# Gathers of a token mixer's tail moved to every second step, and the sums behind them moved back

## The chip, the cores and the metric

The kernel runs on one core of one Trainium2 chip. That core has TensorE (PE in the profile), VectorE (DVE), ScalarE (ACT), GpSimd (POOL) and SyncE (SP), each with its own instruction stream, and 16 DMA engines. The metric is the device time of one execution in microseconds (us). Three runs of the kernel before gave 456.43, 461.09 and 456.13 us, a median of 456.43 us.

## The reference

```python
# x: (32, 128, 128), an LSTM over 128 steps of 32 rows, then a feed-forward layer with 8 experts, 2 chosen per token
def step(carry, xw_t):                      # 128 times, one after the other
    a = xw_t + prev_h @ Wh
    i, f, o = sigmoid(three quarters of a); g = tanh(last quarter)
    next_c = f * prev_c + i * g
    next_h = o * jnp.tanh(next_c)
normed = hidden * rsqrt(mean(hidden ** 2) + 1e-08) * norm_weight
shared = relu(normed @ sw1 + sb1) @ sw2 + sb2
probs = sigmoid(flat @ router_w.T); scores, idx = top_k(probs, 2)
w = scores / (sum(scores) + 1e-06)
routed = sum over the two chosen e of w_e * (relu(flat @ ew1[e] + eb1[e]) @ ew2[e] + eb2[e])
out = x + shared + routed                   # 4096 tokens of 128 values
```

## The kernel before

The 4096 tokens are 32 groups (g) of 128 tokens: a group is four LSTM steps of 32 rows. The groups form five chunks of 8, 6, 8, 8 and 2 groups (`CHUNKS`), numbered 0 to 4. When a chunk's groups have come out of the LSTM, the router places each of its tokens in two rows of a DRAM buffer `x_sorted` in which the rows of one expert stand together (POOL, L528, an indirect DMA for each of the two choices of a group). The buffer is then worked off in tiles of 128 rows, each with the weights of one expert. A tile is a **unit**, and up to four units are a **quad**. There are 131 units (u0 to u130), of which 32 are tiles of the shared expert.

The way of one unit:

- SP loads a quad turned (L472, a DMA transpose into one of three buffers `x_parts`). It waits until the buffer's quad of three before has been used.
- PE's first layer (L1053 to L1060) writes one of three PSUM banks `z_ps`. It waits until DVE has made the low half `h_lo` of the unit three before.
- ACT makes the high half `h_hi` (L565), DVE the low half `h_lo` (L854, from `z_ps` and `h_hi`).
- PE's second layer (L1081 to L1089) of a unit stands two steps behind its first. It waits for that unit's `h_lo`.
- When a quad is done, ACT scales it into a buffer inside `taken` (L571), and SP stores that to the DRAM buffer `eo_sorted` (L451). Quads of the shared expert are added to `x_all` by DVE instead (L860).

When a chunk's last quad has been stored, the results go back to the tokens. For each group g, POOL issues a **gather**: two indirect DMAs (L540), one for each of the two choices, into one of four buffers `got` inside `taken`. It waits for the chunk's stores, and for the sum of group g - 4, whose buffer it takes. DVE then adds the two gathered rows with their shares to `x_all`, the **sum** of a group (`final(g)`: L870 and L872, the first waiting for both DMAs of the gather), and SP writes `x_all[:, g]` out (L456), waiting for that sum.

No planner runs. The order is written out by numbers: all engines walk through the same loop `for s in range(PLAN.end)`, and the class `Plan` gives for each **step** s what stands there: `unit_at` (first layer), `second_at` (second layer, two steps later), `out_at` (store), `load`, `scatter`, `gather`, `final`. A step isn't a time and no engine waits for another at its border. It only sets the order of instructions in each engine's stream, and engines wait on semaphores alone. Within a step DVE has first `h_lo` of the unit of step s - 1, then the shared addition, then the sum of `final[s]`. SP has first the store of `out_at[s]`, then the write of `final[s]`, then the loads. The LSTM ends at step T = 128. The **tail** is what stands at steps from 128 on: one unit per step, no LSTM.

In the tail lie: units u78 to u88 of chunk 2, u89 to u96 of the shared expert (their quads done at steps 141 and 145), u97 to u119 of chunk 3 (first layers at steps 143 to 165, last quad stored at step 168), u120 to u130 of chunk 4 (steps 166 to 176, last quad stored at 179). The gathers of chunk 2 (groups 14 to 21) stand at steps 139 to 146 and its sums at 142 to 149. Those of chunk 3 (groups 22 to 29) stand at 170 to 177 and 173 to 180, those of chunk 4 (groups 30 and 31) at 181, 182 and 184, 185.

Of the kernel before, what the change touches and what calls it, by code (L numbers as in the profile page):

```python
# [14 lines left out]
T = 128  # L15
# [64 lines left out]
def first_group(c):  # L80
    return sum(CHUNKS[:c])


def tiles(c):

    return 2 * CHUNKS[c] + E - 1


def quads_in(c):
    return -(-tiles(c) // QU)  # L90
# [9 lines left out]
class Quad:  # L100


    def __init__(self, begin, chunk, first, units):
        self.begin, self.ready = begin, begin + LOAD_STEPS
        self.chunk, self.first, self.units = chunk, first, units
        self.shared = chunk is None


class Plan:


    def __init__(self):
        self.compare, self.count, self.place = {}, {}, {}
        self.scatter = {}
        quads = [Quad(max(GS * QU * (q + 1) + 4, SPLIT_AT + 4), None, QU * q, QU) for q in range(G // QU)]
        for c in range(NC):
            end = GS * (first_group(c) + CHUNKS[c])
            late = end >= T
            self.compare[c] = end + 2
            self.count[c] = end + (5 if late else 6)  # L120
            at = self.count[c]
            for i in range(CHUNKS[c]):
                at += 2 if (at + 1) % GS == 0 and at + 1 < T else 1
                self.scatter[first_group(c) + i] = at
            ready = at + 2
            quads += [Quad(ready, c, QU * q, min(QU, tiles(c) - QU * q)) for q in range(quads_in(c))]
        quads.sort(key=lambda q: (q.ready, q.chunk is not None, q.chunk or 0, q.first))
        self.quads = quads
        free = 0
        self.unit_at, self.second_at, self.out_at = {}, {}, {}  # L130
        self.load, self.keep = {}, {}
        n = 0
        for i, q in enumerate(quads):
            q.i = i
            first = max(q.ready, free)
            q.unit0 = n
            for j in range(q.units):
                self.unit_at[first + j] = (q, j)
                self.second_at[first + j + 2] = (q, j)
            n += q.units  # L140
            q.first_at, free = first, first + q.units
            q.out = free + 2
            self.out_at[q.out] = q
            begin = q.begin
            if i >= XT_SLOTS:
                begin = max(begin, quads[i - XT_SLOTS].first_at + quads[i - XT_SLOTS].units)
            self.load.setdefault(begin, []).append(q)
        self.units = n
        for i, q in enumerate([q for q in quads if not q.shared]):
            q.r = i  # L150
            q.word = sum(quads_in(c) for c in range(q.chunk)) + q.first // QU
        for i, q in enumerate([q for q in quads if q.shared]):
            q.s = i
            self.keep[GS * (q.first + q.units) + 2] = q
        self.routed = [q for q in quads if not q.shared]
        self.gather, self.final = {}, {}
        last = 0
        for c in range(NC):
            done = max(q.out for q in quads if q.chunk == c)
            for g in range(first_group(c), first_group(c) + CHUNKS[c]):  # L160
                shared = max(q.out for q in quads if q.shared and q.first <= g < q.first + QU)
                at = max(done + 2, last + 1, shared - 3)
                last = at
                self.gather[at] = g
                self.final[at + 3] = g
        self.end = max(max(self.final), max(self.out_at)) + 1

    def stores_before(self, slot, i):
# [979 lines left out]
```

How the kernel before makes its waits and increments, by code:

```python
def wait(eng, sem, value):  # L223
    if value > 0:
        eng.wait_ge(sem, value)
# [180 lines left out]
        @block.sync  # L407
        def _(sp):
            def load_x(i):
                for g in range(*X_BATCHES[i]):
                    sp.dma_start(x_all[:, g, :], x[:, GS * g:GS * (g + 1), :].rearrange("n t d -> t n d")).then_inc(s_x[i], 16)
            sp.dma_start(given[0:N, :], cond).then_inc(s_given_in, 16)
            sp.dma_start(given[GIVEN_NW:GIVEN_NW + 1, :], nw.rearrange("(a p) -> a p", a=1)).then_inc(s_given_in, 16)
            sp.dma_start(given[GIVEN_RW:GIVEN, :], rw).then_inc(s_given_in, 16)
            load_x(0)
            sp.wait_ge(s_consts, 1)
            for p in range(3):
                sp.dma_start(b_raw[32 * p:32 * p + GATES, ROW_B, :], b.rearrange("(k m) -> k m", k=GATES)).then_inc(s_b_in, 16)
            load_x(1)
# [12 lines left out]
                sp.dma_start(b_raw[row, ROW_B2 + SHARED, :], sb2.rearrange("(a m) -> a m", a=1)).then_inc(s_rows_in, 16)  # L433
            for e in (SHARED, *range(E)):
                sp.dma_start(w2_raw(slice(e, e + 1))[:, 0, :, :],
                             (sw2 if e == SHARED else ew2[e]).rearrange("(k p) o -> p k o", p=128)).then_inc(s_w2_in, 16)
            load_x(4)
            sp.wait_ge(s_consts, 2)
            load_x(5)
            load_x(6)
# [21 lines left out]
                for q in PLAN.load.get(s, []):  # L462
                    if q.shared:
                        sp.wait_ge(s_saved[q.s], 16)
                    else:
```

## Time and profile before

| | |
|---|---|
| median of three runs | 456.43 us |
| the profiled execution | 456.65 us |
| its span | 454.5 us |
| PE / DVE / ACT / POOL busy | 357.6 / 317.3 / 214.8 / 155.9 us |
| mean granted TensorE clock, share of full speed | 0.939 |

The span is what the profile covers; 2.15 us of the execution lie outside it. Times in rows are from the span's start. A busy share says how much of the span an engine worked, not whether the end depended on it. For that the rows below show what each engine waited for late in the span. Each shows a start, a duration, the engine, the line, the operation with its output and inputs, and in brackets how long the engine had been idle before it and what ended that.

### The profile page before, as it was taken

The numbers are of one execution on the slowest core, as the hardware profiler recorded it, in microseconds if no ns is written. First come the engines' busy times: TensorE is split into PE (matmuls) and PEld (weight loads), VectorE is DVE, ScalarE is ACT, GpSimd is POOL, SyncE is SP. The second block draws the span as 40 slices with busy tenths as digits, with TensorE's granted clock in tenths as the row PEclk, the third lists the DMA queues.
The fourth block names the chain that finished last, engine by engine and source line by source line (L and its number), as shares of the span: only waits on it lengthen the run. The fifth ranks groups of instructions, "written<-read, shape, count | busy, mean of one in ns | idle before, by whom it ended". The sixth has DMA issues, their size and how long they took to land. (4 is left out here: it accounts for less than half of the span.)

```text
span 454.5 us, 14462 instructions
## 1 busy us (share of the span) xinstructions
PE 357.6 (79%) x5396; PEld 311.1 (68%) x5396; DVE 317.3 (70%) x1277; ACT 214.8 (47%) x626; POOL 155.9 (34%) x246
## 2 busy tenths in 40 slices
PE   3766765767656989999997899999889957999800
PEld 2554544557544878999885799989779945899800
DVE  5587867887986687776889877788888435544521
ACT  2343436655774545666553566545444422344400
POOL 5000100014560006511750464651027776000761
PEclk9999999996955899999999999999989999999955
DMA  5572560390014124514343251434125444542331
GB/s 162 187 206 85 155 155 2 82 291 23 30 42 100 26 48 88 96 50 90 82 91 82 66 116 58 95 94 101 43 42 142 120 99 114 83 94 61 100 107 33
DMA packets 83772, 42.51 MB, mean 94 GB/s; under 512 B 37843, under 2 KB 80247, under 8 KB 83706
## 3 DMA queue, kind: packets, MB, share of 16 engines
q1 hardware_dynamic: 79322, 32.68, 30.6%
q0 software_dynamic: 4096, 8.40, 6.5%
q8 instruction: 45, 0.74, 0.7%
q10 hardware_dynamic: 288, 0.52, 0.3%
q14 instruction: 21, 0.17, 0.1%
HBM read 11.63 MB, written 21.36 MB: 73 GB/s over the span
## 5 line engine op out<-in xcount | busy, mean ns | idle before, releaser
L854 DVE SCALAR_TENSOR_TENSOR h_lo<-z_ps,h_hi 128x512 f16<-128x512 f32 x131 | 89.5, 685 | 27.0 <-ACT h_hi L565 26.8
L565 ACT ACTIVATE h_hi<-z_ps 128x512 f16<-128x512 f32 x131 | 77.4, 591 | 64.2 <-PE z_ps L1060 63.0
L1089 PE MATMUL eo_ps<-w,h_lo 128*128 (+1 forms) x524 | 96.6, 221 | 1.4 <-issue 1.2
L1056 PE MATMUL z_ps<-x_parts,w 128*128 128x128 f16 x524 | 97.2, 223 | 0.0
L1060 PE MATMUL z_ps<-x_parts,w 128*128 128x128 f16 x524 | 96.9, 222 | 0.0
L1057 PE MATMUL z_ps<-x_parts,w 128*128 128x128 f16 x524 | 96.8, 222 | 0.0
L1085 PE MATMUL eo_ps<-w,h_hi 128*128 (+1 forms) x524 | 96.7, 221 | 0.0
L1086 PE MATMUL eo_ps<-w,h_hi 128*128 (+1 forms) x524 | 96.4, 220 | 0.0
L961 PE MATMUL gate_ps<-h_a,wh_parts 128*128 128x32 f16 x1016 | 47.4, 182 | 46.2 <-DVE h_a L889 46.0
L961 PEld LDWEIGHTS gate_ps<-h_a,wh_parts 128*128 128x128 f16 x1016 | 40.5, 100 | 63.2 <-DVE h_a L889 61.3
L528 POOL DMA_INDIRECT x_sorted<-x_row,place x64 | 63.5, 993 | 57.3 <-DVE place L837 40.0
L540 POOL DMA_INDIRECT taken<-eo_sorted,place x64 | 61.1, 954 | 56.4 <-DMA eo_sorted<-taken 37.5
L577 ACT ACTIVATE gates<-gate_ps,unit 128x128 f32<-128x128 f32 x128 | 46.8, 366 | 59.0 <-PE gate_ps L961 52.5
L586 ACT ACTIVATE tanh_c<-gates 128x32 f32<-128x32 f32 x128 | 29.3, 229 | 86.2 <-DVE gates L884 86.0
L921 PE MATMUL gate_ps<-x_t,wx 128*128 128x128 f32 x256 | 67.5, 356 | 0.0
L516 POOL TENSOR_TENSOR sum_eps<-sum_sq,eps_rms 128x1 f32<-128x1 f32 x32 | 7.2, 225 | 171.6 <-ACT square L583 171.6
L1057 PEld LDWEIGHTS z_ps<-x_parts,w 128*128 (+1 forms) x524 | 52.2, 100 | 16.5 <-issue 1.4
L1089 PEld LDWEIGHTS eo_ps<-w,h_lo 128*128 128x128 f16 x524 | 51.3, 98 | 3.5 <-issue 2.2
L921 PEld LDWEIGHTS gate_ps<-x_t,wx 128*128 128x128 f32 x256 | 52.4, 242 | 1.6
L1053 PE MATMUL z_ps<-picks,bias 96*128 96x512 bf16 x131 | 50.9, 388 | 3.3 <-issue 3.3
L1056 PEld LDWEIGHTS z_ps<-x_parts,w 128*128 (+1 forms) x524 | 51.9, 99 | 0.4
L1060 PEld LDWEIGHTS z_ps<-x_parts,w 128*128 (+1 forms) x524 | 51.9, 99 | 0.0
(182 smaller groups left out, 689.6 us busy)
## 6 DMA issues: line engine op xcount, KB each, us to landing
eo_sorted<-taken SPq DMA_DIRECT2D x21, 256.0 KB
x_sorted<-zeros SPq DMA_DIRECT2D x3, 1472.0 KB, 8.2
x_all<-in_x_dram SPq DMA_DIRECT2D x32, 64.0 KB
w_raw<-in_L_ffn_ew_dram SPq DMA_DIRECT2D x2, 1024.0 KB, 7.9
x_rows<-x_row SPq DMA_DIRECT2D x8, 256.0 KB, 2.6
out_dram<-x_all SPq DMA_DIRECT2D x32, 64.0 KB
x_sorted<-zeros SPq DMA_DIRECT2D x1, 1216.0 KB, 12.2
hs<-in_L_ffn_ew_dram SPq DMA_DIRECT2D x4, 256.0 KB, 4.2
```

The source lines that it names most:

```text
L528: pool.indirect_dma_start(x_sorted[c][:, :], bass.IndirectOffsetOnAxis(place[c][:, w, j:j + 1], 0), x_row[:, g, :, :].rearrange("p k d -> ...
L540: pool.indirect_dma_start(got[g % G_SLOTS][:, w, :], None, eo_sorted[c][:, :], bass.IndirectOffsetOnAxis(place[c][:, w, j:j + 1], 0)).then ...
L565: nc.scalar.activation(h_hi[u % H_SLOTS][:, :], z_ps[u % Z_SLOTS][:, :], ACT.Relu).then_inc(s_relu, 1)
L854: nc.vector.scalar_tensor_tensor(h_lo[u % H_SLOTS][:, :], z_ps[u % Z_SLOTS][:, :], 0.0, h_hi[u % H_SLOTS][:, :], ALU.max, ALU.subtract).th ...
L921: nc.tensor.matmul(gate_ps[g % 2][:, k * 128:(k + 1) * 128], wx[:, k * D:(k + 1) * D], x_t[g % 2][:, :], start=False, stop=False, skip_gro ...
L961: last = nc.tensor.matmul(bank[:, c0:c0 + N], wh_parts[:, w, k * D:(k + 1) * D], state[:, cols], start=False, stop=(s % GS == GS - 1), ski ...
L1056: nc.tensor.matmul(out_k, w1[0][k][:, e, :], parts[:, 0, cols], start=False, stop=False, skip_group_check=True)
L1057: nc.tensor.matmul(out_k, w1[0][k][:, e, :], parts[:, 1, cols], start=False, stop=False, skip_group_check=True)
L1060: last = nc.tensor.matmul(out_k, w1[1][k][:, e, :], parts[:, 0, cols], start=False, stop=(k == KT - 1), skip_group_check=True)
L1085: nc.tensor.matmul(eo, hi[:, cols], w2[0][k][:, e, :], start=False, stop=False, skip_group_check=True)
L1086: nc.tensor.matmul(eo, hi[:, cols], w2[1][k][:, e, :], start=False, stop=False, skip_group_check=True)
L1089: last = nc.tensor.matmul(eo, lo[:, cols], w2[0][k][:, e, :], start=False, stop=(k == KT - 1), skip_group_check=True)
```

## The change

In `Plan`, the step of a gather is at least one after the gather before it. It is now at least two after, if that one stands in the tail. The sum stands five steps behind its gather in the tail, where it stood three behind. The gathers of chunk 2 then stand at steps 139, 141, ... 153 and its sums at 144, 146, ... 158. For chunk 3 they stand at 170, 172, ... 184 and 175, 177, ... 189, for chunk 4 at 186, 188 and 191, 193. The loop's end goes from 186 to 194.

```diff
             for g in range(first_group(c), first_group(c) + CHUNKS[c]):
                 shared = max(q.out for q in quads if q.shared and q.first <= g < q.first + QU)
-                at = max(done + 2, last + 1, shared - 3)
+                at = max(done + 2, last + (2 if last >= T else 1), shared - 3)
                 last = at
                 self.gather[at] = g
-                self.final[at + 3] = g
+                self.final[at + (5 if at >= T else 3)] = g
```

The streams of PE, ACT and POOL are the same, instruction by instruction. Those of DVE and SP are the same instructions in another order.

DVE around the sums of chunk 2, before. The first row is u95's `h_lo`, then sums (L870 and L872) of groups 14, 15 and 16 after `h_lo` of u95, u96 and u97; L860 is the addition of a quad of the shared expert:

```order
L854 SCALAR_TENSOR_TENSOR h_lo<-z_ps,h_hi 128x512
L870 SCALAR_TENSOR_TENSOR x_all<-taken,share,x_all 128x128
L872 SCALAR_TENSOR_TENSOR x_all<-taken,share,x_all 128x128
L854 SCALAR_TENSOR_TENSOR h_lo<-z_ps,h_hi 128x512
L870 SCALAR_TENSOR_TENSOR x_all<-taken,share,x_all 128x128
L872 SCALAR_TENSOR_TENSOR x_all<-taken,share,x_all 128x128
L854 SCALAR_TENSOR_TENSOR h_lo<-z_ps,h_hi 128x512
L870 SCALAR_TENSOR_TENSOR x_all<-taken,share,x_all 128x128
L872 SCALAR_TENSOR_TENSOR x_all<-taken,share,x_all 128x128
```

The same place now. The first row is `h_lo` of u95, u96 and u97:

```order
L854 SCALAR_TENSOR_TENSOR h_lo<-z_ps,h_hi 128x512 x3
L870 SCALAR_TENSOR_TENSOR x_all<-taken,share,x_all 128x128
L872 SCALAR_TENSOR_TENSOR x_all<-taken,share,x_all 128x128
L854 SCALAR_TENSOR_TENSOR h_lo<-z_ps,h_hi 128x512
L860 SCALAR_TENSOR_TENSOR x_all<-eo_ps,eo_unit,x_all 128x512
L854 SCALAR_TENSOR_TENSOR h_lo<-z_ps,h_hi 128x512
L870 SCALAR_TENSOR_TENSOR x_all<-taken,share,x_all 128x128
L872 SCALAR_TENSOR_TENSOR x_all<-taken,share,x_all 128x128
```

The sum of group 14 moved behind two more `h_lo`, that of group 15 behind three more, and two `h_lo` stand between one sum and the next from there on.

SP in chunk 3 and at the end, before (-) and now (+): L472 is a load, L456 a write of one group's result, L451 a store to `eo_sorted`. The piece is the end of the stream:

```order
 L451 DMA eo_sorted3<-taken 128x3x128
 L451 DMA eo_sorted4<-taken 128x4x128
-L456 DMA out_0_dram<-x_all 4x32x128 x3
+L456 DMA out_0_dram<-x_all 4x32x128
 L451 DMA eo_sorted4<-taken 128x4x128
-L456 DMA out_0_dram<-x_all 4x32x128 x3
+L456 DMA out_0_dram<-x_all 4x32x128
 L451 DMA eo_sorted4<-taken 128x3x128
-L456 DMA out_0_dram<-x_all 4x32x128 x4
+L456 DMA out_0_dram<-x_all 4x32x128 x8
 L231 UNCONDITIONAL_BRANCH
```

Chunk 4's last store stood behind the writes of groups 22 to 27; it stands now behind those of 22 and 23. Earlier in the stream, the load of u105 to u108 moved ahead of the writes of groups 14 and 15, and the three loads after it stand behind four, four and two fewer writes than before.

## Rows read from the trace of the kernel before

**Rows 1.** The chain that ended last, from 380 us on: start, us, what it was

```profile
383.13 3.31 DMA taken<-eo_sorted,place
386.47 0.36 DVE x_all L870
...
416.60 0.58 ACT taken L571
417.20 2.05 DMA eo_sorted<-taken
...
419.51 0.94 POOL taken L540
...
439.26 1.15 issue
...
444.15 2.52 DMA taken<-eo_sorted,place
...
447.09 0.35 DVE x_all L872
```

**Rows 2.** The chain, 362 to 390 us, the first layer of one unit in it

```profile
388.89 0.22 PE z_ps L1053
...
389.78 0.06 PE eo_ps L1081
```

**Rows 3.** Waits of PE from 345 us on: us in total, times, longest

```profile
PE eo_ps L1081 <- DVE h_lo L854: 7.6, 8, 2.6
```

**Rows 4.** Timeline of DVE, the sums of chunk 2 and the end

```profile
361.82 0.69 DVE L854 SCALAR_TENSOR_TENSOR h_lo<-z_ps,h_hi 128x512 f16<-128x512 f32 x1 [0.27 <-ACT h_hi L565]
368.10 0.38 DVE L870 SCALAR_TENSOR_TENSOR x_all<-taken,share,x_all 128x128 f32<-128x128 f32 x1 [5.59 <-DMA taken<-eo_sorted,place]
...
368.78 0.69 DVE L854 SCALAR_TENSOR_TENSOR h_lo<-z_ps,h_hi 128x512 f16<-128x512 f32 x1
370.65 0.35 DVE L870 SCALAR_TENSOR_TENSOR x_all<-taken,share,x_all 128x128 f32<-128x128 f32 x1 [1.19 <-DMA taken<-eo_sorted,place]
...
374.77 0.74 DVE L860 SCALAR_TENSOR_TENSOR x_all<-eo_ps,eo_unit,x_all 128x512 f32<-128x512 f32 x1
...
424.87 0.69 DVE L854 SCALAR_TENSOR_TENSOR h_lo<-z_ps,h_hi 128x512 f16<-128x512 f32 x1 [0.17 <-ACT h_hi L565]
```

**Rows 5.** Timeline of ACT, the relus of u97, u98 and u106

```profile
365.36 0.60 ACT L565 ACTIVATE h_hi<-z_ps 128x512 f16<-128x512 f32 x1 [1.96 <-PE z_ps L1060]
366.98 0.60 ACT L565 ACTIVATE h_hi<-z_ps 128x512 f16<-128x512 f32 x1 [1.02 <-PE z_ps L1060]
...
389.82 0.60 ACT L565 ACTIVATE h_hi<-z_ps 128x512 f16<-128x512 f32 x1 [2.00 <-PE z_ps L1060]
```

**Rows 6.** Timeline of PE, the first matmul of u97

```profile
364.27 0.39 PE L1053 MATMUL z_ps<-picks,bias 96*128 96x512 bf16 x1 [0.77 <-issue]
```

**Rows 7.** Timeline of POOL, the first gathers of chunk 2

```profile
364.36 0.97 POOL L540 DMA_INDIRECT taken<-eo_sorted,place  x1 [1.03 <-DMA eo_sorted<-taken]
365.64 0.96 POOL L540 DMA_INDIRECT taken<-eo_sorted,place  x1 [0.30 <-issue]
```

**Rows 8.** SP's queue, loads of u97 and u101, and chunk 4's last store

```profile
359.57 1.29 SPq L472 DMA_TRANSPOSE x_parts<-x_sorted  x1
...
361.59 1.25 SPq L472 DMA_TRANSPOSE x_parts<-x_sorted  x1
...
437.14 0.47 SPq L451 DMA_DIRECT2D eo_sorted<-taken  x1
```

**Rows 9.** Busy us (instructions), PEclk, DMA share, GB/s in four stretches

```profile
core 0: us, PE busy (x) PEld busy (x) DVE busy (x) ACT busy (x) POOL busy (x), PEclk, DMA share, GB/s
362.00:390.00 28.00, 19.83 (x280) 16.02 (x279) 12.81 (x28) 6.73 (x12) 16.17 (x18) 1.00 0.51 117
390.00:416.00 26.00, 25.98 (x415) 23.70 (x413) 11.06 (x16) 11.68 (x20) 0.00 (x0) 1.00 0.42 82
...
434.00:454.50 20.50, 0.00 (x0) 0.00 (x0) 3.88 (x12) 0.00 (x0) 7.81 (x9) 0.50 0.22 58
```

## The prediction

> **What bounds the kernel now.** I read four views, from the end backwards.
>
> First the chain that ended last [rows 1]. Its last part is POOL: from 419.51 us it issues the gathers of chunks 3 and 4, twenty of them, and DVE's last sum follows the last gather. The sixteen gathers of chunk 3 take from 419.51 to 439.26, so 1.24 us each, or 2.5 us for a group, and each starts where the one before ended. POOL had stood idle before 419.51: what released it is the store of chunk 3's last quad (417.20, landing 2.05 us later), which followed ACT at 416.60, which followed PE. So the end moves by as much as chunk 3's last quad moves.
>
> Second, what PE waited for in the tail [rows 3]: 7.6 us on DVE's `h_lo`, in 8 waits, the longest 2.6 us. No other releaser is near that.
>
> Third, why DVE was late there [rows 4]. Behind `h_lo` of u95 (361.82) it stands at the sum of group 14 for 5.59 us, until the gathered rows land at 368.10. Only then comes `h_lo` of u96, at 368.78, though its inputs were there long before. The same happens at seven more sums: the rows of group 15 land at 370.65, those of group 21 at 386.47 [rows 1, 4]. Eight groups every 2.5 to 2.9 us, with one unit's `h_lo` between two of them: the units run at POOL's pace.
>
> Fourth, how fast they would run [rows 5]. The relus of u97 and u98 are 1.62 us apart, since PE had work in hand. From u97 (365.36) to u106 (389.82) it takes 24.46 us. Nine units at 1.62 us are 14.58. The rest, **9.88 us**, is what the sums of chunk 2 cost. A second reading agrees: from 362 to 390 us PE made 280 matmuls in 28 us, from 390 to 416 it made 415 in 26 [rows 9]. At that second rate 280 take 17.5 us, so 10.5 us are missing, of which 0.77 us stands before u97 and isn't due to DVE [rows 6].
>
> **The change, part by part.** *POOL.* Its stream is the same, so the spacing of the gathers by itself does nothing. It has two waits that could move: on the stores (below) and on the sum four groups back (below).
>
> *DVE, sums of chunk 2.* No instruction is added. The first sum moves behind `h_lo` of u97, each later one two units on. One sum then stands in 2 x 1.62 = 3.24 us of work, and a group's gather takes 2.5, so only the first can be early. I walk through it. PE's first layer of u97 starts at 364.27 [rows 6], its relu at 365.36 and lasts 0.60 us [rows 5], and `h_lo` (0.69 us) follows at about 365.99, to 366.68. Then DVE stands at group 14's sum until 368.10 and ends it 0.75 us later. `h_lo` of u98 runs from 368.78 to 369.47 [rows 4]. When does PE need it? First layer of u98 at 364.27 + 1.62 = 365.89; its second layer is two units later and behind a first layer of 0.89 us [rows 2]: 365.89 + 3.24 + 0.89 = 370.02. It is 0.55 us early. The shared addition (0.74 us) and `h_lo` of u99 end by 370.9, needed at 371.64. Group 15 landed at 370.65, in time. So PE need not stop at all.
>
> *SP, loads.* The load of u105 to u108 moves ahead of the writes of groups 14 and 15, so it is issued at about 362.84, when SP is done with that of u101 [rows 8], and moves its bytes while group 14's gathers land. Of what that costs no row shows the same meeting. The nearest are two landings, counted from the end of POOL's instruction: group 14's was 368.10 - (365.64 + 0.96) = 1.50 us, group 21's, with a load issued beside it, 386.47 - (383.13 + 0.94) = 2.40 us [rows 1, 4, 7]. So 0 to 0.9 us later, and less the 0.55 us in hand, 0 to 0.35 us of stop. I take 0.3, since a load is certain to be under way here. The Trainium skill (DMA: Bandwidth & Descriptors, Issuing engines are not separate DMA queues) says that DMAs of all engines run on the same 16 DMA engines and interleave. By that rule moving the load forward speaks against the change, and the sum would use the 0.35 us. The rows of group 21 agree with it.
>
> The next load (u109 to u112) now stands behind the writes of groups 14 and 15 alone, about 372.7. It takes 1.25 us to issue and at most 364.27 - (359.57 + 1.29) = 3.41 us to land [rows 6, 8], so is there by 377.4. The first layer of u109 is due at 364.27 + 12 x 1.62 = 383.7. This cover is gone only if SP falls 6 us back.
>
> *Effect on chunk 3's store.* 9.88 - 0.3 = 9.58. From u106 to u119 nothing changes, and PE was full there (25.98 of 26 us, [rows 9]). I take **-9.5 us**, since a few tenths of irregular spacing between quads may lie in the 9.88 too.
>
> *Sums of chunk 3, and the ring of four buffers.* The gather of group 26 is the ninth instruction of its kind, 10.0 us behind the first, and waits for the sum of group 22, which is seven steps behind the store instead of five. In today's times: `h_lo` of u127 is at 424.87, in the flow that of u128 at 426.49, its end 427.18, the sum's end 427.9, which is 8.4 us behind 419.51. The sum of group 23 follows `h_lo` of u130: 429.73 + 0.69 + 0.73 = 431.15, 11.6 us behind, against 12.5 for the gather of group 27. Both are in time, by 1.6 and 0.9 us. From group 24 on there is no unit left, and DVE takes each as it lands. Cost 0. If that cover goes, POOL waits (second rival).
>
> *Chunk 4's store.* SP issues it at 437.14, behind six writes. Now it stands behind two, and comes right after PE's end, some 5 us before POOL needs it. Was POOL waiting for it? The chain shows 1.15 us ahead of that gather and calls it issue [rows 1], where 0.3 is usual [rows 7]. By the distance of the store of chunk 3 it landed at 439.19, just before POOL was free at 439.26. So the gain lies between 0 and 0.85 us. I take 0, as the row names no wait.
>
> *End.* The last gather (444.15) plus 2.52 us, two additions to 447.44, the last write and what follows: the same instructions, 0.
>
> **Sum.** 456.65 - 9.5 = **447.1 us**, against the profiled execution's own 456.65. That is 0.2 us above the median shown (456.43), too little to correct for.
>
> **Rivals.**
>
> 1. *The waits come back in part*, from landings slower than any here, as the loads and writes now meet the gathers otherwise, or from an earlier sum on DVE that pushes the next `h_lo`. For it: 0.55 us in hand is thin, and the DMA share is already 0.51 there [rows 9]. Against: two units pass between sums, and what is lost at one is made good at the next, where 3.24 us stand against 2.5. If half of the eight sums stop PE for 0.8 us each, 3.2 us: 450.3. Going by the skill's rule above, with a load beside each of the four that lie near one, it is this same case, at 0.35 us each, 1.4 us in all: 448.5. Chance of 449 to 451.9: 0.08.
>
> 2. *The ring of four holds POOL* (slower than before). The place is the wait of the gathers of groups 26 and 27 on sums that now stand 7 and 9 steps behind the store. It decides from the point where a step in chunk 4 takes over 1.8 us: (12.5 - 0.73) / (11.6 - 0.73) x 1.62 = 1.75. That happens if the granted clock falls to its lower level of 1.2 GHz, since a unit is PE's work: 3.24 us per step puts the sum of group 23 at 2 x 10.9 + 0.7 = 22.5 us, POOL 10.0 us late, 457.1; with the fall from chunk 3's last four units on another 6.5 us, **463.6 us**. For it: PE would have no pause from u97 to the end of its work. Against: the clock was 1.00 through 26 us of full work and also with pauses, and fell to 0.50 only when PE had stopped [rows 9]. Chance 0.02.
>
> 3. *PE's stop has another cause that the sums hide*, and the loads take their place. It would leave 5 us or more of the 9.88: 452 to 456. For it: 0.77 us before u97 was on no engine [rows 6]. Against: the margin of 6 us above. With it goes the case that the new order does nothing, against which the changed order of DVE speaks. Chance 0.04.
>
> **How the numbers follow.** The forecast as such (445.9 to 449) has 0.86, rivals 0.08, 0.02 and 0.04. Its ends: no stop and all 0.85 us of chunk 4's store, 456.65 - 9.88 - 0.85 = 445.9; a stop of 0.35 us at each of four more sums, 448.5. Two executions may differ by half a microsecond either way, and part of rival 1 belongs inside: the range is 445.4 to 450.3. About 1% (4.6 us) is what a measurement of this kernel can tell from no change. Faster by more, below 451.9: forecast and rival 1, 0.94. Within: rival 3, 0.04. Slower: 0.02.
>
> **What would show each step.** DVE's wait ahead of L870 for group 14 about 1.4 us in place of 5.59, and next to none at groups 15 to 21; PE's wait on `h_lo` from 7.6 us to under 1; nine units from u97 to u106 in about 15 us; chunk 3's last store near 407.7 and POOL's first gather of it near 410; then gathers without a gap at 1.24 us, ending the span near 445. Wrong if the stores come early and POOL then pauses before the gathers of groups 26 or 27 (rival 2), if PE stops at L1053 instead of L1081 (rival 3), or if DVE stands for over 2 us at several sums (rival 1).

## The result, and the profile after

| | before | changed |
|---|---|---|
| first measurement: median (lowest) | 457.55 (456.13) us | 445.10 (444.99) us |
| its ratio, 95% interval | | 0.9708 (0.9667 to 0.9749) |
| second measurement, beside experiments | 457.29 (456.04) us | 446.11 (445.32) us |
| its ratio | | 0.9755 (0.9707 to 0.9803) |
| profiled execution, span | 456.65, 454.5 us | 445.08, 443.0 us |

The change makes the kernel faster by 2.5 to 3%. The forecast was 447.1 us in a range of 445.4 to 450.3, and the first measurement lies 0.3 us below that range. The direction and the cause at the sums of chunk 2 held. The gain was 11.5 us of span where I had summed 9.5.

PE's and DVE's waits of the changed kernel from 345 us on (total us, times, longest), to be set beside [rows 3]:

```profile
PE z_ps L1053 <- issue: 0.7, 1, 0.7
```

```profile
DVE h_lo L854 <- ACT h_hi L565: 31.6, 39, 1.8
DVE x_all L870 <- DMA taken<-eo_sorted,place: 11.0, 7, 3.2
```

PE's 7.6 us of waiting on `h_lo` are gone altogether. DVE waits more in total, but on ACT, which is to say on PE's pace, and its waits for gathered rows are at group 14 and behind the last unit.

The timeline of DVE at the first sums of chunk 2, beside [rows 4]:

```profile
362.87 0.69 DVE L854 SCALAR_TENSOR_TENSOR h_lo<-z_ps,h_hi 128x512 f16<-128x512 f32 x1 [0.93 <-ACT h_hi L565]
365.34 0.69 DVE L854 SCALAR_TENSOR_TENSOR h_lo<-z_ps,h_hi 128x512 f16<-128x512 f32 x1 [1.78 <-ACT h_hi L565]
367.26 0.35 DVE L870 SCALAR_TENSOR_TENSOR x_all<-taken,share,x_all 128x128 f32<-128x128 f32 x1 [1.23 <-DMA taken<-eo_sorted,place]
...
367.92 0.68 DVE L854 SCALAR_TENSOR_TENSOR h_lo<-z_ps,h_hi 128x512 f16<-128x512 f32 x1
368.52 0.74 DVE L860 SCALAR_TENSOR_TENSOR x_all<-eo_ps,eo_unit,x_all 128x512 f32<-128x512 f32 x1
369.18 0.68 DVE L854 SCALAR_TENSOR_TENSOR h_lo<-z_ps,h_hi 128x512 f16<-128x512 f32 x1
369.80 0.35 DVE L870 SCALAR_TENSOR_TENSOR x_all<-taken,share,x_all 128x128 f32<-128x128 f32 x1
```

`h_lo` of u96 and u97 now run before the sum of group 14, which waits 1.23 us in place of 5.59. Group 15's needs no wait at all. The relus of u97 and u106, beside [rows 5]:

```profile
364.71 0.60 ACT L565 ACTIVATE h_hi<-z_ps 128x512 f16<-128x512 f32 x1 [1.87 <-PE z_ps L1060]
...
379.33 0.60 ACT L565 ACTIVATE h_hi<-z_ps 128x512 f16<-128x512 f32 x1 [1.02 <-PE z_ps L1060]
```

14.62 us for nine units, against 24.46. And POOL at chunk 3's first gather and around chunk 4's first, beside [rows 1]:

```profile
408.87 0.94 POOL L540 DMA_INDIRECT taken<-eo_sorted,place  x1 [25.74 <-DMA eo_sorted<-taken]
...
427.62 0.94 POOL L540 DMA_INDIRECT taken<-eo_sorted,place  x1 [0.30 <-issue]
428.86 0.94 POOL L540 DMA_INDIRECT taken<-eo_sorted,place  x1 [0.30 <-issue]
...
432.61 0.95 POOL L540 DMA_INDIRECT taken<-eo_sorted,place  x1 [0.30 <-issue]
```

Put together, by stretches between the same instructions in both traces:

| stretch | before | changed | difference |
|---|---|---|---|
| span's start to relu of u95 (nothing moved yet) | 361.19 | 360.62 | -0.57 |
| to relu of u97 | 4.17 | 4.09 | -0.08 |
| relu u97 to relu u106 | 24.46 | 14.62 | -9.84 |
| to ACT's last quad of chunk 3 | 26.78 | 26.63 | -0.15 |
| to POOL's first gather of chunk 3 | 2.91 | 2.91 | 0 |
| first to last gather | 24.64 | 23.74 | -0.90 |
| last gather to DVE's last addition | 2.94 | 3.01 | +0.07 |
| sum | | | -11.47 |

So 9.84 us came from PE's stop, 0.9 us from POOL's pause ahead of chunk 4's first gather, and 0.57 us arose before the first instruction that the change moves. The last is not the change: the eleven traces of kernels with chunks of 8, 6, 8, 8 and 2 groups, which all have the same instructions up to there, have u95's relu anywhere from 360.62 to 362.32 us, and 360.62 is the changed kernel's.

### The profile page after: what moved, and what is told of

Its sections match the earlier page's. It is cut to its first block, busy times and chain, and to the rows that moved or that the text cites. A ratio compares the mean times of both kernels' runs of the same rounds, so it can differ in the third digit from the quotient of the medians.

```text
span 443.0 us, 14462 instructions
## 1 busy us (share of the span) xinstructions
PE 356.3 (80%) x5396; PEld 312.0 (70%) x5396; DVE 317.1 (72%) x1277; ACT 214.9 (49%) x626; POOL 156.0 (35%) x246
## 4 chain that ended last, share of the span: by engine, by line
PE 51%; DVE 29%; ACT 9%; issue 6%; DMA 3%; POOL 1%; DVEq 0%; POOLq 0%
PE gate_ps L961 6%; PE z_ps L1053 6%; PE z_ps L1056 5%; PE z_ps L1057 5%; PE z_ps L1060 5%; PE eo_ps L1089 5%; PE eo_ps L1085 5%; PE eo_ps L1086 5%; DVE h_lo L854 4%; ACT tanh_c L586 4%; DVE uv L881 4%; DVE gates L884 3%; PE gate_ps L921 3%; DVE h_a L889 3%; ACT gates L577 3%
```

## The experiments

Theory: the gain is PE's stop at the sums of chunk 2 (9.8 us) and POOL's wait for chunk 4's last store (0.9 us); the rest is the difference of two executions. Rivals: the pause of 1.15 us was issue time, as the chain names it; the five steps count in themselves, by giving gathers time to land; PE's short stops in chunk 4 count too.

**The new order for chunk 2 alone, and for chunks 3 and 4 alone.**

```diff
-                at = max(done + 2, last + (2 if last >= T else 1), shared - 3)
+                at = max(done + 2, last + (2 if last >= T and c == 2 else 1), shared - 3)
...
-                self.final[at + (5 if at >= T else 3)] = g
+                self.final[at + (5 if at >= T and c == 2 else 3)] = g
```

The other kernel has `c > 2` in both places.

> The new order for chunk 2 alone (groups 14 to 21); chunks 3 and 4 as before. My account of the change: nearly all of it is PE's stop at the sums of chunk 2 (u97 to u106 in 24.46 us before, 14.62 after, so 9.8), and 0.85 us is POOL's pause ahead of chunk 4's first gather, which stays here. Expected 9.8 us under the kernel before, PE without a wait on h_lo from 360 to 410 us, and the pause of 1.15 us still there. Rival A: the pause was plain issue time and went by chance; then this kernel is as fast as the changed one. Rival B: the spacing in chunk 3 matters for the end; then under 9 us.

> The new order for chunks 3 and 4 alone; chunk 2 as before. By my account PE's stops at chunk 2 stay (24.5 us from u97 to u106), those after u127 go but lie beside POOL's gathers and are worth nothing, and chunk 4's last store is no longer behind the writes of groups 24 to 27: 0.85 us under the kernel before, with 0.3 us ahead of the gather of group 30. Rival A (the pause was issue time): 0. Rival B (PE's stops in chunk 4 count): 2 us or more.

Measured: chunk 2 alone 447.82 us (lowest 446.96), ratio 0.9786 (0.9732 to 0.9841); chunks 3 and 4 alone 457.84 us (455.20), ratio 0.9970 (0.9936 to 1.0004), both beside a kernel before of 459.86 us (455.87). With chunk 2 alone, lowest against lowest, 8.9 us went, where 9.8 were expected and rival B had under 9. The time alone doesn't decide between them. The trace does: its execution took 447.16 us, 9.5 us less than the 456.65 of the kernel before, though u95's relu came 0.52 us later in it. The relus of u97 and u106 stand at 365.86 and 380.49, 14.63 us apart, and POOL's pause stayed:

```profile
428.77 0.94 POOL L540 DMA_INDIRECT taken<-eo_sorted,place  x1 [0.30 <-issue]
430.91 0.94 POOL L540 DMA_INDIRECT taken<-eo_sorted,place  x1 [1.20 <-issue]
```

That is 0.90 us over the usual 0.30 idle, against 0.85 before the change. PE still stopped once for 1.6 us in chunk 4 here, and first to last gather took 24.62 us, as before the change: PE's stop there is worth nothing. With chunks 3 and 4 alone the time can't be told from no change, but that stretch is 23.72 us, as in the changed kernel, while PE's stops in chunk 2 remain (365.59 to 392.61, 27.02 us between the same relus). These are more than the 24.46 of the kernel before: group 21's rows took 1.8 us longer to land (4.18 against 2.40), and the granted clock fell behind two of PE's stops (0.67 from 370 to 374 us, 0.61 from 390 to 394), where it stayed at 1.00 in the first trace [rows 9]. So the old order costs some executions more than the 9.84 us. How much of the 11.2 and 12.45 us between the medians this makes isn't shown. The two halves of the change are thus separate: chunk 2's order carries PE's stop, chunk 3's the pause.

**The kernel before with SP alone changed: chunk 4's stores ahead of the writes.**

```diff
+            held = []
             for s in range(PLAN.end):
...
                 if s in PLAN.final:
-                    g = PLAN.final[s]
+                    held.append(PLAN.final[s])
+                while held and (held[0] < first_group(3) or s >= max(PLAN.out_at)):
+                    g = held.pop(0)
                     sp.wait_ge(s_final, g + 1)
```

> The kernel before in which SP alone is changed: the writes of groups 22 to 31 stand behind chunk 4's last store. No other engine's stream differs. By my account the store is issued at about 434 us in place of 437.14, POOL's pause ahead of group 30's gather falls from 1.15 to 0.3 us, and the time by 0.85 us. Rival A (issue time, as the chain called it and as my forecast took it): no change. Rival C: the held writes pile up behind the last sum, and the time grows by 1 us or more.

Measured 458.75 us (lowest 455.27), ratio 0.9975 (0.9942 to 1.0008). A change of 0.85 us is a ratio of 0.9981, so the time alone can't tell it from none. The trace can:

```profile
422.52 0.94 POOL L543 DMA_INDIRECT taken<-eo_sorted,place  x1 [35.65 <-DMA eo_sorted<-taken]
...
441.24 0.94 POOL L543 DMA_INDIRECT taken<-eo_sorted,place  x1 [0.30 <-issue]
442.49 0.95 POOL L543 DMA_INDIRECT taken<-eo_sorted,place  x1 [0.30 <-issue]
...
446.24 0.94 POOL L543 DMA_INDIRECT taken<-eo_sorted,place  x1 [0.30 <-issue]
```

No pause is left, and first to last gather is 23.72 us in place of 24.64. No other engine's stream was touched. The rival of issue time falls. SP's held writes cost nothing that shows: from DVE's last addition to the end of the span it takes 7.15 us here and 7.41 in the kernel before.

**The changed kernel with that store late again.** It has a `write(g)` for SP's write that is done once per group, and calls it for groups 24 to 27 ahead of the store:

```diff
+                if s == max(PLAN.out_at):
+                    for g in range(24, 28):
+                        write(g)
                 if s in PLAN.out_at and not PLAN.out_at[s].shared:
```

> The changed kernel in which chunk 4's last store stands again behind the writes of groups 24 to 27. The write of group 27 waits for its sum, which ended at 427.5 us in the changed kernel; the store then goes at about 428.1 and lands 2.05 us later, 430.2, where POOL wants it at 428.6. So POOL pauses some 1.6 to 2 us there and the time is 1.3 to 1.9 us over the changed kernel's. Rival A: no change.

Measured 448.52 us (lowest 446.82), so 1.5 to 1.8 us over the changed kernel's lowest in its two measurements. SP's queue and POOL:

```profile
429.00 0.47 SPq L462 DMA_DIRECT2D eo_sorted<-taken  x1
```

```profile
429.12 0.94 POOL L549 DMA_INDIRECT taken<-eo_sorted,place  x1 [0.30 <-issue]
432.61 1.03 POOL L549 DMA_INDIRECT taken<-eo_sorted,place  x1 [2.54 <-issue]
```

The pause is 2.54 us, and first to last gather takes 26.11 us against 23.74, so 2.37 more, where 1.3 to 1.9 were expected. It grows and vanishes with the store, in both directions. These rows also show how my forecast came to have it at nothing: from the store's issue to the gather it takes 432.61 - 429.00 = 3.61 us here and 440.41 - 437.14 = 3.27 in the kernel before, where chunk 3's store, of the same size, took 419.51 - 417.20 = 2.31 [rows 1, 8]. While chunk 3's went, POOL issued no gathers, and SP had issued nothing since a load 4.4 us before. Chunk 4's went beside POOL's gathers and right behind SP's writes of groups. The gathers alone are not the reason. In the kernel with chunks of 6 and 4 groups (below), POOL had issued nothing for 10 us when a store of the same size went, 0.9 us behind a write and 1.7 us behind another store, and it took 425.47 - 422.69 = 2.78 us:

```profile
422.69 0.37 SPq L451 DMA_DIRECT2D eo_sorted<-taken  x1
```

```profile
425.47 0.94 POOL L540 DMA_INDIRECT taken<-eo_sorted,place  x1 [13.22 <-DMA eo_sorted<-taken]
```

How much the gathers and how much SP's own writes add, no run separates. The Trainium skill (DMA: Bandwidth & Descriptors, Issuing engines are not separate DMA queues) has all engines' DMAs on the same 16 DMA engines, interleaved; these rows agree, with 0.5 to 1.3 us more for a store that has others beside it.

**The changed kernel again, and each half of the edit.** One kernel has the five steps alone (`last + 1`, `at + 5`), the other the spacing alone (`last + 2`, `at + 3`), each in the tail only.

> The changed kernel once more, beside the others of this call. Executions of the kernel before spread from 455.9 to 463.1 us in the call before this one, and their traces differ in how fast gathered rows and loads land (the rows of group 21 took 2.40 us in one trace and 4.2 us in another). My account: some 0.65 us of the 11.5 us between the two first traces arose before the first instruction that moved, so is no part of the change. Then the best executions of both differ by 10.9 us or so (455.9 against 445.0), and the medians by as much or more, since late landings stop PE in the order before and not in the new one. Rival: the 0.65 us belongs to the change; then u96's relu comes at 362.2 us here again, as in the first trace of the changed kernel, not spread over 362 to 364.

> Sums five steps behind their gathers, but gathers at every step again, so the sums of chunk 2 stand at steps 144 to 151, one unit between two. By my account DVE keeps up at groups 14 to 16 and then waits for POOL's pace: the sum of group 21 ends where POOL lets it (some 385.6 us), with h_lo of u105 behind it, which the flow wants at 378.3; less 1.7 us in hand PE stops 5.5 us in all in place of 9.8. With the 0.85 us of chunk 4's store: 5 to 5.5 us under the kernel before, 6 us over the changed kernel. Rival: the distance of five steps alone does it (a gather is given time to land, whatever the spacing); then as fast as the changed kernel.

> Gathers at every second step, sums three steps behind again. POOL's stream is that of the kernel before, so all that changes is where sums stand: 142, 144, ... 156. By my account DVE stands at group 14's sum with h_lo of u96 to u98 behind it, some 5 us late of which 1.7 were in hand, so PE stops once, for 3.3 us, and then catches no further wait. 3.3 us over the changed kernel, 7.4 us under the one before. Rival: gathers need the five steps to land at each group; then PE stops at every sum, and little is won.

| kernel | median (lowest) | ratio to before | relu u97 to u106 |
|---|---|---|---|
| changed, again | 446.11 (445.32) | 0.9755 (0.9707 to 0.9803) | 15.42 us |
| five steps alone | 453.16 (451.84) | 0.9894 (0.9843 to 0.9945) | 21.28 us |
| spacing alone | 451.23 (448.20) | 0.9844 (0.9784 to 0.9904) | 16.95 us |

Before: 457.29 us (lowest 456.04). Neither half is enough. The five steps alone leave DVE at POOL's pace, since one unit between two sums is 1.62 us and a group of gathers 2.5. The timeline of DVE in that kernel, the first additions of groups 18, 19 and 20:

```profile
381.14 0.35 DVE L870 SCALAR_TENSOR_TENSOR x_all<-taken,share,x_all 128x128 f32<-128x128 f32 x1 [1.17 <-DMA taken<-eo_sorted,place]
...
385.98 0.35 DVE L870 SCALAR_TENSOR_TENSOR x_all<-taken,share,x_all 128x128 f32<-128x128 f32 x1 [3.50 <-DMA taken<-eo_sorted,place]
...
387.55 0.35 DVE L870 SCALAR_TENSOR_TENSOR x_all<-taken,share,x_all 128x128 f32<-128x128 f32 x1 [0.23 <-DMA taken<-eo_sorted,place]
```

It is 6.5 us over the changed kernel (lowest to lowest), where 6 were expected, so the rival of landing time falls. Its trace is of its slowest execution (456.74 us) and holds more than POOL's pace: the rows of group 19 landed 3.94 us behind the end of POOL's instruction, where those of chunk 2 took 1.50 to 2.40 us in the kernel before, and the stop of PE that followed (2.38 us) had a granted clock of 0.60 behind it (388 to 392 us). Only a part of the 21.28 us is thus the order's. The spacing alone is 2.9 us over by the lowest and 5.1 by the median, with 3.3 expected; PE waits on `h_lo` once, for 1.1 us, in its trace, and not at every sum, as its rival would have it. There u97 came late for another reason, which hid part of the stop at group 14.

That reason shows in the second trace of the changed kernel, too, whose execution took 450.20 us where the fastest took 445.32. PE's first matmul of u97, and windows of PE busy, then granted clock, DMA share and GB/s:

```profile
367.13 0.61 PE L1053 MATMUL z_ps<-picks,bias 96*128 96x512 bf16 x1 [2.62 <-issue]
```

```profile
core 0: us, PE busy (x) PEld busy (x) DVE busy (x) ACT busy (x) POOL busy (x), PEclk, DMA share, GB/s
350.00:364.00 14.00, 14.00 (x228) 13.03 (x227) 7.88 (x17) 6.02 (x11) 10.65 (x12) 1.00 0.33 94
364.00:369.00 5.00, 2.38 (x25) 1.93 (x22) 0.69 (x1) 0.41 (x1) 1.70 (x3) 0.81 1.05 215
369.00:372.00 3.00, 3.00 (x41) 2.75 (x39) 1.14 (x3) 1.14 (x2) 2.39 (x3) 0.74 0.22 60
372.00:390.00 18.00, 18.00 (x290) 16.59 (x288) 11.53 (x24) 7.79 (x14) 11.70 (x13) 1.00 0.56 130
```

SP issued the load of u97 at 362.46 us there, against 358.95 in the first trace of the changed kernel and 359.57 in the kernel before [rows 8]. It waits until chunk 3's last scatter has landed, which was 1.29 us behind the end of POOL's instruction in those two traces and 2.89 us here. Why it landed late stays open. PE stood for 2.62 us in place of 0.77, the granted clock then fell to 0.74, and u98's relu came 2.41 us behind u97's in place of 1.62. Relu of u97: 369.05 against 364.71, 4.34 us later. Of these 1.57 us were there at u95 (362.19 against 360.62), and 2.77 lie between u95 and u97, where the load is. With the clock's 0.79 us that is the 5.1 us between the spans of 448.1 and 443.0. The same late load is in the trace of the kernel before with SP changed (2.7 us) and in those of the two halves (2.8 and 2.7 us), so it belongs to no order of sums. It lies on the path of the kernel before and of the changed one alike, and with the clock makes 3.6 of the 5.1 us between these two executions. The numbers expected came near (10.7 us between the lowest, 11.2 between the medians, where 10.9 and as much or more were expected), and u96's relu at 363.81 speaks against the rival, but my reason, that the changed kernel would be spared late landings, was wrong.

**POOL's pace sets the end.** The changed kernel with two more indirect DMAs, of the same rows into a spare tile; and the changed kernel with sums seven steps behind.

```diff
+                    if g == first_group(3):
+                        for w in range(2):
+                            pool.indirect_dma_start(spare[:, w, :], None, eo_sorted[c][:, :],
+                                                    bass.IndirectOffsetOnAxis(place[c][:, w, j:j + 1], 0)).then_inc(s_spare, 16)
```

```diff
-                self.final[at + (5 if at >= T else 3)] = g
+                self.final[at + (7 if at >= T else 3)] = g
```

> The changed kernel with two indirect DMAs more in POOL's stream, ahead of the gather of group 22, of the same rows into a spare tile that nothing reads. If the end is POOL's stream from chunk 3's last store on, which my sum rests on, each costs its 1.25 us: 2.5 us over the changed kernel. Rival: the end is set by PE's last units and chunk 4's store; then nothing, or under 1 us.

> Sums seven steps behind their gathers in the tail. In chunk 2 nothing is to be won, as PE has no wait left. In chunk 3 the sum of group 22 then follows h_lo of u130 and ends 11.7 us behind the first gather, where the gather of group 26, which takes its buffer, stands at 10.0: by the ring of four POOL is held once for 1.7 to 2 us, and the time is that much over the changed kernel's. Rival: the ring doesn't hold, since POOL waits for something else there; no change.

Two more DMAs: 448.88 us (lowest 447.67), ratio 0.9798 (0.9728 to 0.9867), 2.35 us over the changed kernel's lowest and 2.8 over its median in the second measurement: 2.5 were expected, and under 1 by the rival. In the traces, from ACT's last quad of chunk 3 to the last gather it takes 29.13 us against 26.65, 2.48 more. Seven steps: 447.56 us (lowest 447.32), ratio 0.9755 (0.9697 to 0.9813), 2.0 us over by the lowest and 1.5 by the median. Its POOL shows the ring of four at the gather of group 26:

```profile
418.03 0.95 POOL L540 DMA_INDIRECT taken<-eo_sorted,place  x1 [0.30 <-issue]
421.11 0.94 POOL L540 DMA_INDIRECT taken<-eo_sorted,place  x1 [2.13 <-DVE x_all L872]
```

2.13 us idle where 0.30 is usual, and 25.58 us from first to last gather where 23.74 is, so 1.84 us, against 1.7 to 2 expected. Five steps leave that ring slack, seven don't.

**Other chunk sizes.** `CHUNKS = (8, 6, 8, 7, 3)` and `(8, 6, 8, 6, 4)` in the changed kernel, in place of `(8, 6, 8, 8, 2)`.

> The changed kernel with chunks of 8, 6, 8, 7 and 3 groups in place of 8, 6, 8, 8 and 2. If the end is POOL's pace from chunk 3's last store on (20 gathers at 1.25 us), then chunk 3, with two tiles fewer, is stored 3.2 us earlier, POOL issues its 14 gathers until about 423.1 us, and those of chunk 4 (6 gathers) follow when its last store has landed, near 424, to end at 431.5 in place of 433.5: 2 us under the changed kernel. Rival: the routing of a chunk of 7 groups that ends before the LSTM does costs the LSTM steps as much; then the LSTM ends later and the gain is nought or less.

> Chunks of 8, 6, 8, 6 and 4 groups. Chunk 4's last store lands no earlier than with 7 and 3 (PE has the same 34 units), near 424 to 425 us, and 8 gathers follow it in place of 6: 2.5 us over the version with 7 and 3, which puts it level with the changed kernel or up to 1 us over it. Rival: what 7 and 3 won lies in the stretch before the tail (fewer late loads), not in POOL's share; then 6 and 4 is as good as 7 and 3.

| chunks 3 and 4 | median (lowest) | ratio to before | first to last gather, pause ahead of chunk 4's first |
|---|---|---|---|
| 8 and 2 (changed kernel) | 446.11 (445.32) | 0.9755 (0.9707 to 0.9803) | 23.72 us, 0.30 us |
| 7 and 3 | 442.94 (442.14) | 0.9673 (0.9634 to 0.9712) | 25.31 us, 1.71 us |
| 6 and 4 | 446.60 (446.45) | 0.9733 (0.9675 to 0.9792) | 36.69 us, 13.2 us |

POOL with 7 and 3:

```profile
405.97 0.94 POOL L540 DMA_INDIRECT taken<-eo_sorted,place  x1 [27.54 <-DMA eo_sorted<-taken]
...
422.38 0.94 POOL L540 DMA_INDIRECT taken<-eo_sorted,place  x1 [0.30 <-issue]
425.03 0.94 POOL L540 DMA_INDIRECT taken<-eo_sorted,place  x1 [1.71 <-DMA eo_sorted<-taken]
```

With 7 and 3, POOL starts 2.9 us earlier than in the first trace of the changed kernel and waits 1.7 us for chunk 4's store: the two are nearly balanced. With 6 and 4 it waits 13.2 us, and eight gathers follow the last store. 7 and 3 is 3.2 us faster than the changed kernel measured beside it, where 2 were expected, and 3.66 us faster than 6 and 4, which was measured at another time, where 2.5 were. The rivals of both fall. PE shows no wait at all from 340 us on in the trace of 7 and 3, and its six runs lie within 1.5 us. Not all of the 3.2 us is explained: between its trace and the first of the changed kernel, POOL's start 2.90 us earlier and its stretch 1.57 us longer make the last gather come 1.33 us earlier. The rest may lie in that load of u97, which now falls elsewhere; no run separates it.

## Why the prediction was right and where it was wrong

*PE's stop at the sums of chunk 2: right, under-sized by 0.34 us.* The rows gave 9.88 us, of which I kept 9.5. It gave 9.84. Of the two deductions, the stop of 0.3 us at u98 did not come: with the load of u105 issued beside them, group 14's gathers landed in 1.62 us (367.26 less 365.64) where they took 1.50 before, and the 0.55 us in hand covered the 0.12. The rule of the Trainium skill (DMA: Bandwidth & Descriptors, Issuing engines are not separate DMA queues) spoke against the change by 0.35 us, and the trace shows no such stop; the bound from group 21's landing (0.9 us) was the wrong neighbour. The irregular spacing was no part of the 9.88 either; from u106 to chunk 3's store it gave another 0.15. The waits of [rows 3] were no measure of the cost: of their 7.6 us, 1.59 is a stop in chunk 4 (at 432.26 us) that is worth nothing, and the 6.0 left are less than the 9.84 between the relus.

*Chunk 4's store: wrong.* This term of the sum failed. I had bounds of 0 and 0.85 us and took 0, on the grounds that the chain named the 1.15 us "issue" and that a store lands 2.05 us after its issue. Both grounds fell: the pause goes away when SP alone is changed, and this store took 3.27 us to release POOL. The stretch gave 0.90 us. A gap nearly four times as long as its neighbours, right where a wait stands in the code, should have counted as that wait.

*The offset of an execution: missing, and what left the range.* The sum was made against one profiled execution, and 0.57 us of the difference arose before the change's first instruction. My allowance of half a microsecond was to cover that together with all else at the low end. Executions of the kernel before spread by 7 us and those of the changed one by 5, which the three runs shown hinted at (456.13 to 461.09). With 9.84, 0.15 and 0.90 the sum is 10.9 us, or 445.8 us; what took the measured 445.1 below the range's 445.4 is that offset. The low end already held all of the 9.88 and 0.85 us, so the store's term moved the forecast, not the range. Luck has a part in it: the first four executions of the changed kernel all lie within 444.99 to 445.29 us, and the median of the second measurement, 446.11, is inside the range.

*The ring of four: right.* POOL was not held, at five steps; at seven it was, for 1.84 us where the same arithmetic gave 1.7 to 2.

*Rivals.* PE's stop returned nowhere in the two traces of the changed kernel (rival 1), the clock stayed at 1.00 in the first (rival 2), and no load took the sums' place (rival 3). In the second, a load and the clock did what the forecast had for neither: the late load of u97 costs 2.8 us and the clock 0.8, before the sums even begin.

## What to carry to other kernels

An in-order engine that serves two masters should hold work for the slow one at the slow one's pace: here two units' `h_lo` (3.24 us) between two sums whose gathers take 2.5 us. Spacing and distance are separate knobs. The spacing must exceed the producer's period, and the distance must cover the first landing; but it must also stay under what the ring of buffers allows. Before costing a gap in the stream that ends the kernel at nothing, look at what the code waits for there, and whether another queue stands behind writes that nobody needs.

## What was not expected of the hardware

A DMA store of 192 KB took 2.31 us from issue to the instruction that waited for it when it went alone, 2.78 us behind a write and another store, and 3.27 and 3.61 us behind writes and beside POOL's gathers. The landing of the same two gathers of group 21 took 2.40 us in one execution and 4.18 in another (the new order for chunks 3 and 4 alone, where the sum's rows came at 387.99 after POOL's end at 383.81). The granted clock fell to 0.81 and 0.74 around a stop of PE of 2.62 us, and to 0.67 behind one of 2.13 us (the new order for chunks 3 and 4 alone, 370 to 374 us), but stayed at 1.00 from 362 to 390 us in the kernel before, which had a stop of 2.6 us in that stretch as well [rows 3, 9]. The length of a stop alone doesn't tell these apart, and no run of mine does.
